# Attention's last group taken by sequences, token masks in bf16 written an eighth per group, and one counting table written beside the routed steps

## The chip, the cores and the metric

One core of a Trainium2 chip runs the whole kernel. The metric is the device time in microseconds (us) of one execution; the median of 3 runs is given, and beside it one execution that was profiled.

## The reference

Three residual blocks over x, which has 4 sequences of 256 tokens with 256 channels (1024 tokens in all):

```python
x = x + attn(layernorm(x))      # 16 heads of 128; weights are codes times scales per block of 32 rows
x = x + xattn(layernorm(x))     # the token's id picks one of 4 experts: y = (silu(h Wg) * (h Wu)) Wd, all three = ctx
x = x + ffn(layernorm(x))       # router: sigmoid(h R), top 4 of 32 experts, gated sum; plus a shared expert
```

In attention each head and sequence is softmax(q k^T / sqrt(128)) v, and the heads' outputs are projected by Wo and added to x. In xattn a token belongs to expert min(id // 3125, 3), with id clipped to 0..12499. In ffn the four chosen scores are divided by their sum.

## The kernel before

Five engines run five instruction streams that meet at semaphores. fp32 operands of matmuls are split into a high and a low part (hi, lo, both fp32r), and a product is three matmuls (lines 727 to 729): ScalarE (ACT) writes the high part of a result from PSUM, VectorE (DVE) subtracts it from PSUM and so writes the low part. GpSimd (POOL) multiplies the weight codes by their scales and writes the weights' low part (`prep`, lines 526 and 529); ACT writes the high part between the two.

**Attention** runs in 8 groups (g) of 2 heads. A group has 8 pairs: pair i is head i // 4 of the group (hp) and sequence i % 4 (b). A group is written as 8 slots, and in slot i each engine does its part for several pairs at once: TensorE (PE) does `scores` of pair i, a projection tile, `turn` (transposes) of pair i-2, `attend` of pair i-3 and a second projection tile. DVE does `maxima` of pair i (lines 1265 and 1269: the row maximum, and -scale times it, nmax), the division of pair i-1 (lines 1286 and 1289: prob), and the low parts pT_lo and oT_lo of the pairs i-2 and i-3. ACT does the exponentials of pair i (line 1096), for which it waits on nmax, and the high parts. The tiles of a slot stand in `slot_tiles` by (kind, weights, head, half or sequence): "qk" tiles project queries or keys of the group's second head, "v" tiles the values, "next" tiles the next group's first head, and "w" tiles are the output projection of a sequence for both heads of the group before, which DVE adds to x_acc (line 1244). The last group has no "next" tiles; after its 8 slots come 4 more (the drain), in each of which stands the output projection of one sequence for the last group's own two heads. `Plan` numbers all tiles.

Groups 1 to 6 are a loop on each engine; groups 0 and 7 are written out. Weights come in four chunks: H0 and H1 (queries and keys of the two heads), VC (values), WC (output). Of a group's 8 `prep` steps on POOL four multiply and four subtract.

**The second layer norm** needs x_acc of 512 tokens (a half, that is two sequences). For half 0 it stands on DVE in the drain's slot PAIRS + 2, and its parts are `statistics`, `variances`, `reciprocals`, `rows` (lines 657 to 686); ACT takes the square root (line 694), PE transposes (`ln_tensor`, line 706), and ACT and DVE split the result into hT_hi and hT_lo (lines 712 and 718).

**The routed steps** (RSTEPS = 16, 8 for each half) are the xattn experts: PE's `pre(n)` (512 columns), ACT's SiLU into gact (line 1161), POOL's multiplication of gact by the mask of the step's expert (line 595), DVE's product (line 1342), ACT's high part (1156), DVE's low part (1326), and PE's `post`, which runs 3 steps behind `pre`. The masks are [128, 4, 1024] in fp32: POOL writes them at the head of its last group (`masks`, lines 555 and 559), from the token ids.

**The router** follows (lines 1336 to 1439): third layer norm, logits on PE (927), sigmoid on ACT (1193), the top 4 on DVE, and a chain of small DVE operations that gives each token's expert tiles. Comparisons with counting tables turn numbers into one-hot arrays: iota_e (32 x 32), iota_s (128 x 32) and iota_tc (64 x 32), all fp16, which POOL writes after the last routed step (lines 598 to 604), in memory that the routed steps' operands hold until then. The shared expert's steps (gate_up, silu, product, turn, down) are interleaved. Then 64 tiles of expert work run with rows gathered by indirect DMA, and a last gather and weighted sum end the kernel.

## Time and profile before

| | us |
|---|---|
| median of 3 runs | 588.01 |
| lowest, highest | 586.92, 588.57 |
| profiled execution, its own time | 587.22 |
| profiled execution, span | 585.46 |

| engine | busy us | share of the span |
|---|---|---|
| PE | 510.1 | 87% |
| DVE | 425.8 | 73% |
| ACT | 288.2 | 49% |
| POOL | 234.2 | 40% |

The span is counted from the first recorded instruction to the last; 1.8 us of the execution lie around it. Times in rows count from the span's start. Attention takes the span up to 345 us, the routed steps run from 350 to 401 us, the router to 441 us, the experts' tiles from there to about 555 us beside the gathers, and the last gathers end it. The granted PE clock is written as 1.00 for 2.4 GHz and 0.50 for 1.2 GHz; a value between is the mean of a stretch.

### The profile page before, as it was taken

To read this page: it belongs to the slowest core of one execution; us is meant where nothing else is said; L and a number is where in the kernel's file an instruction comes from. 1 tells how busy PE (TensorE), PEld (TensorE's weight loads), DVE (VectorE), ACT (ScalarE), POOL (GpSimd) and SP (SyncE) were. 2 spreads that over 40 slices of the span, in tenths; PEclk is the share of its full clock that TensorE was granted. 3 is DMA by queue.
4 is the path that set the end of the run, shared out by engine and by line. 5 is a ranking of instruction groups with operands and counts; after the bars stand their busy time and mean duration, and the time that the engine had idled before them with its cause. 6 is when DMAs were issued, how large, how long until landed. Compare 5 with 4: busy or idle time off the path is not lost.

```text
span 585.5 us, 11617 instructions
## 1 busy us (share of the span) xinstructions
PE 510.1 (87%) x3305; PEld 452.0 (77%) x3306; DVE 425.8 (73%) x967; ACT 288.2 (49%) x785; POOL 234.2 (40%) x221
## 2 busy tenths in 40 slices
PE   6899999999999999999998779996837999999800
PEld 6688898998988989989897668896625888888600
DVE  6689988889889898898898776568685444444532
ACT  3476666556566565565654525443401444444400
POOL 3426405113133041131383004445006766777773
PEclk9999999999999999999998888999876999999955
DMA  7252212202012021020072009981101555424642
GB/s 207 73 150 53 62 22 63 56 27 63 27 37 65 14 70 46 27 63 0 0 246 77 2 15 306 277 264 37 36 2 37 152 155 148 121 82 120 197 128 87
DMA packets 60893, 52.91 MB, mean 90 GB/s; under 512 B 5545, under 2 KB 58623, under 8 KB 60800
## 3 DMA queue, kind: packets, MB, share of 16 engines
q1 hardware_dynamic: 55888, 43.97, 25.2%
q0 software_dynamic: 4704, 8.44, 5.7%
q8 instruction: 16, 0.26, 0.2%
q10 hardware_dynamic: 272, 0.13, 0.1%
q14 instruction: 13, 0.11, 0.1%
HBM read 46.21 MB, written 14.68 MB: 104 GB/s over the span
## 4 chain that ended last, share of the span: by engine, by line
PE 60%; DVE 17%; POOL 8%; issue 7%; ACT 4%; DMA 2%; DVEq 0%; POOLq 0%; ACTq 0%; SPq 0%
PE bank L727 15%; PE bank L728 14%; PE bank L729 14%; PE bank L900 7%; POOL yg L643 5%; PE bank L807 3%; PE bank L908 3%; DVE qk_lo L1257 3%; DVE rmax L1265 2%; POOL xg_last L632 2%; PE bank L1013 2%; DVE nmax L1269 2%; DVE prob L1289 2%; ACT qk_hi L1088 1%; ACT prob L1096 1%
## 5 line engine op out<-in xcount | busy, mean ns | idle before, releaser
L529 POOL TENSOR_TENSOR w_lo<-st_c,w_hi 128x512 fp32r<-128x512 f32 x32 | 41.3, 1291 | 213.7 <-ACT w_hi L1059 213.7
L1096 ACT ACTIVATE prob<-bank,nmax 128x256 f32<-128x256 f32 x128 | 59.5, 470 | 110.0 <-DVE nmax L1269 110.0
L900 PE MATMUL bank<-moe_w,xT 128*128 x256 | 67.6, 388 | 0.0
L1356 DVE TENSOR_TENSOR hid<-bank,sg 128x128 f32<-128x128 f32 x72 | 20.9, 291 | 53.1 <-ACT sg L1176 52.4
L727 PE MATMUL bank<-hT_hi,w_lo 128*128 128x512 f32 x128 | 52.9, 413 | 5.7 <-DVE qk_lo L1257 2.6
L1257 DVE SCALAR_TENSOR_TENSOR qk_lo<-bank,b_col,qk_hi 128x512 fp32r<-128x512 f32 x64 | 47.8, 747 | 12.9 <-ACT qk_hi L1088 12.0
L1265 DVE TENSOR_REDUCE rmax<-bank 128x2 f32<-128x512 f32 x64 | 43.9, 686 | 15.9 <-PE bank L729 15.3
L1289 DVE TENSOR_SCALAR prob<-prob,rinv 128x256 f32<-128x256 f32 x128 | 53.2, 457 | 2.3
L1176 ACT ACTIVATE sg<-bank 128x128 f32<-128x128 f32 x72 | 19.8, 277 | 69.7 <-PE bank L900 69.6
L728 PE MATMUL bank<-hT_lo,w_hi 128*128 128x512 f32 x128 | 50.8, 397 | 0.0
L729 PE MATMUL bank<-hT_hi,w_hi 128*128 128x512 f32 x128 | 50.4, 394 | 0.0
L1088 ACT ACTIVATE qk_hi<-bank,b_col 128x512 fp32r<-128x512 f32 x64 | 44.0, 687 | 9.8 <-PE bank L729 8.3
L900 PEld LDWEIGHTS bank<-moe_w,xT 128*128 128x128 f32 x256 | 44.9, 196 | 3.5
L1297 DVE TENSOR_TENSOR pT_lo<-bank,pT_hi 128x512 fp32r<-128x512 f32 x64 | 43.6, 681 | 3.0 <-ACT pT_hi L1122 3.0
L526 POOL TENSOR_TENSOR st_c<-st_c,st_s 128x512 f32<-128x512 f32 x32 | 41.2, 1288 | 9.1 <-DVE h_row L686 5.6
L727 PE MATMUL bank<-pT_hi,v_lo 128*128 128x256 f32 x128 | 41.9, 328 | 2.6 <-DVE pT_lo L1297 2.2
L807 PE MATMUL bank<-ident,prob 128*128 128x128 f32 x256 | 39.4, 278 | 1.8 <-DVE prob L1289 1.8
L727 PE MATMUL bank<-w_hi,oT_lo 128*128 128x256 f32 x128 | 37.2, 291 | 2.4 <-DVE qk_lo L1257 2.4
L1122 ACT CAST pT_hi<-bank 128x512 fp32r<-128x512 f32 x64 | 38.1, 595 | 2.1 <-PE bank L807 2.1
L595 POOL TENSOR_TENSOR x_in<-x_in,mask 128x512 f32<-128x512 f32 x16 | 20.9, 1307 | 44.1 <-ACT x_in L1161 44.1
L908 PE MATMUL bank<-moe_w,hidT 128*128 x128 | 38.3, 382 | 0.0
L727 PE MATMUL bank<-w_hi,hT_lo 128*128 128x256 f32 x128 | 36.5, 285 | 2.0 <-DVE qk_lo L1257 2.0
(189 smaller groups left out, 1605.1 us busy)
## 6 DMA issues: line engine op xcount, KB each, us to landing
y_dram<-ysb SPq DMA_DIRECT2D x64, 128.0 KB, 2.2
moe_w<-in_w_gate SPq DMA_DIRECT2D x8, 512.0 KB, 8.2
moe_w<-in_w_up SPq DMA_DIRECT2D x8, 512.0 KB, 7.9
moe_w<-in_w_down SPq DMA_DIRECT2D x4, 1024.0 KB, 8.4
st_c<-in_wq_codes SPq DMA_DIRECT2D x16, 128.0 KB
st_c<-in_wk_codes SPq DMA_DIRECT2D x16, 128.0 KB
st_c<-in_wv_codes SPq DMA_DIRECT2D x8, 256.0 KB
st_c<-in_wo_codes SPq DMA_DIRECT2D x8, 256.0 KB
```

The source lines that it names most:

```text
L727: pe.matmul(o, l_lo, r_hi, start=start, stop=False, skip_group_check=share)
L728: pe.matmul(o, l_hi, r_lo, start=False, stop=False, skip_group_check=share)
L729: return pe.matmul(o, l_hi, r_hi, start=False, stop=stop, skip_group_check=share)
L807: mm = pe.transpose(bP[i % 2][:, kt * S + qt * P:kt * S + qt * P + P], prob[:, i % 4, qt, kt * P:kt * P + P], ident[:, :])
L900: mm = pe.matmul(bG[n % 2][:, 0:2 * FI], xT_of(kt), w, start=kt == 0, stop=kt == KT - 1)
L908: pe.matmul(bY[n % 2][:, 0:D], hidT[:, n % 2, :], w, start=True, stop=True).then_inc(t_dn, 1)
L1088: act.activation(qk_hi[:, hp, m, n * HALF:(n + 1) * HALF], src[:, :], ACT.Identity, bias=b_col[:, bass.ds(g_h + m * H, 1)]).then_inc(a_qk, 1)
L1096: ex = act.activation(prob[:, i % 4, qt, :], bS[i % 2][:, qt * S:(qt + 1) * S], ACT.Exp, bias=nmax[:, i % 2, qt:qt + 1], scale=SCALE, accu ...
L1257: dve.scalar_tensor_tensor(out=qk_lo[:, hp, m, n * HALF:(n + 1) * HALF], in0=src[:, :], scalar=b_col[:, bass.ds(g_h + m * H, 1)], in1=qk_h ...
L1265: dve.tensor_reduce(rmax[:, i % 2, :], bS[i % 2][:, :].rearrange("p (q k) -> p q k", q=2), AX.X, ALU.max).then_inc(v_m1, 1)
L1289: sc = dve.tensor_scalar(prob[:, j % 4, qt, :], prob[:, j % 4, qt, :], rinv[:, j % 2, qt:qt + 1], None, ALU.mult)
L1297: dve.tensor_tensor(pT_lo[:, j % 2, :, :].rearrange("p a b -> p (a b)"), bP[j % 2][:, :], pT_hi[:, j % 2, :, :].rearrange("p a b -> p (a b ...
```

## The change

What it does, in the order of the program:

1. **Masks.** Their type is bf16. POOL's loop over groups is written out (8 plans), and at the end of groups 0 to 6, after the WC chunk, and at the head of group 7, stands an eighth of the masks: 4 tensor_scalar and 2 tensor_tensor operations over 128 of the 1024 tokens.
2. **Last group by sequences.** In group 7 the pairs go in the order (0,0), (0,1), (1,0), (1,1), (0,2), (0,3), (1,2), (1,3) of (head, sequence). The tiles of its slots are in another order, and the output projections of sequences 0 and 1 for the last two heads (now named with head 1) stand in slots 6 and 7; those of sequences 2 and 3 in the drain's slots PAIRS + 2 and PAIRS + 3. ACT's high part of the last WC chunk moves from slot 6 to slot 5. The second layer norm's half 0 is spread over the drain: statistics in slot PAIRS, variances in the next, reciprocals and rows in PAIRS + 2, PE's transposes and DVE's hT_lo in PAIRS + 3.
3. **One table.** iota_s has memory of its own and is written in 16 pieces of 256 elements, one behind each routed step's mask multiplication on POOL. It serves for iota_e (its first 32 values) and iota_tc (its first 64). tok_id is written with the constants in group 0.
4. **Router.** ACT loads the Sigmoid table before it waits for the logits, and silu(2) stands behind the sigmoid; DVE's product(2) stands behind the `max` operations.

```diff
+MASK_PIECE = T // G
+MASK_STEPS = 2 * 4 - 2
...
+LAST_ORDER = [(0, 0), (0, 1), (1, 0), (1, 1), (0, 2), (0, 3), (1, 2), (1, 3)]
...
+    if last:
+        return [[("qk", Q, 1, 0), ("w", W, 0, 0)],
+                [("qk", K, 1, 0), ("w", W, 0, 1)],
+                [("qk", Q, 1, 1), ("v", V, 0, 0)],
+                [("v", V, 0, 1), ("w", W, 0, 2)],
+                [("qk", K, 1, 1), ("w", W, 0, 3)],
+                [("v", V, 0, 2), None],
+                [("v", V, 0, 3), ("w", W, 1, 0)],
+                [None, ("w", W, 1, 1)]]
...
         if self.last:
-            for b in range(B):
-                self.tiles.append((PAIRS + b, ("w", W, 0, b), start + n, n, 1))
+            for i, b in ((PAIRS + 2, 2), (PAIRS + 3, 3)):
+                self.tiles.append((i, ("w", W, 1, b), start + n, n, 1))
                 n += 1
+
+    def pair_of(self, i):
+
+        if self.last and 0 <= i < PAIRS:
+            return LAST_ORDER[i]
+        return i % PAIRS // B, i % B
...
-        mask = sb("mask", [P, NROUTE, T])
+        mask = sb("mask", [P, NROUTE, T], BF16)
+        iota_s = sb("iota_s", [P, SLOTS, CH], F16)
...
-        iota_e = later("iota_e", [P, NE, CH], F16)
-        iota_s = later("iota_s", [P, SLOTS, CH], F16)
-        iota_tc = later("iota_tc", [P, TILES, CH], F16)
-        later("gap", [P, TILES, CH], F16)
+        in_tile = later("in_tile", [P, TILES, CH], F16)
+        later("gap", [P, NE + SLOTS + TILES, CH], F16)
...
-            def masks():
+            def masks(g):
 
                 pool.wait_ge(d_ids, 16)
                 per = VOCAB // NROUTE
+                sl = slice(g * MASK_PIECE, (g + 1) * MASK_PIECE)
                 for e in range(NROUTE):
-                    pool.tensor_scalar(mask[:, e, :], ids[:, :], float(per * e) if e else float(per), None,
+                    pool.tensor_scalar(mask[:, e, sl], ids[:, sl], float(per * e) if e else float(per), None,
                                        ALU.is_ge if e else ALU.is_lt).then_inc(p_mask, 1)
-                pool.wait_ge(p_mask, NROUTE)
+                pool.wait_ge(p_mask, g * MASK_STEPS + NROUTE)
                 for e in range(1, NROUTE - 1):
-                    pool.tensor_tensor(mask[:, e, :], mask[:, e, :], mask[:, e + 1, :], ALU.subtract).then_inc(p_mask, 1)
+                    pool.tensor_tensor(mask[:, e, sl], mask[:, e, sl], mask[:, e + 1, sl], ALU.subtract).then_inc(p_mask, 1)
...
+                pool.iota(tok_id[:, :].rearrange("p (k t) -> p k t", k=TOPK), pattern=[[0, TOPK], [P, NT]],
+                          base=-T, channel_multiplier=1, allow_small_or_imprecise_dtypes=True).then_inc(p_const, 1)
...
             def body(pl):
                 g = pl.g
                 if pl.last:
-                    masks()
+                    masks(g)
                 for c in ((WC,) if pl.last else (H0, VC, H1, WC)):
                     ahead = 0 if c == WC else 1
...
                         constants()
-
-            over_groups(pool, body)
-
-
-            pool.wait_ge(p_mask, 2 * NROUTE - 2)
+                if not pl.last:
+                    masks(g)
+
+            for g in range(G):
+                body(Plan(g))
+
+
+            pool.wait_ge(p_mask, G * MASK_STEPS)
             for n in range(RSTEPS):
                 half, e, ft = routed(n)
                 pool.wait_ge(a_z, n + 1)
                 pool.tensor_tensor(gact[:, n % 4, :], gact[:, n % 4, :], mask[:, e, half * HALF:(half + 1) * HALF],
                                    ALU.mult).then_inc(p_gm, 1)
-            pool.wait_ge(t_y, RSTEPS)
-            pool.iota(iota_e[:, :, :], pattern=[[1, NE], [0, CH]], base=0, channel_multiplier=0,
-                      allow_small_or_imprecise_dtypes=True).then_inc(p_many, 1)
-            pool.iota(iota_s[:, :, :], pattern=[[1, SLOTS], [0, CH]], base=0, channel_multiplier=0,
-                      allow_small_or_imprecise_dtypes=True).then_inc(p_many, 1)
-            pool.iota(iota_tc[:, :, :], pattern=[[1, TILES], [0, CH]], base=0, channel_multiplier=0,
-                      allow_small_or_imprecise_dtypes=True).then_inc(p_many, 1)
-            pool.iota(tok_id[:, :].rearrange("p (k t) -> p k t", k=TOPK), pattern=[[0, TOPK], [P, NT]],
-                      base=-T, channel_multiplier=1, allow_small_or_imprecise_dtypes=True).then_inc(p_many, 1)
-
+                some = SLOTS // RSTEPS
+                pool.iota(iota_s[:, n * some:(n + 1) * some, :], pattern=[[1, some], [0, CH]], base=n * some, channel_multiplier=0,
+                          allow_small_or_imprecise_dtypes=True).then_inc(p_many, 1)
 
...
-                    wait(pe, v_o, pl.pair(PAIRS if final else 0) - B + n + 1)
+                    wait(pe, v_o, pl.pair(LAST_ORDER.index((1, n)) if final else n - B) + 1)
...
-                hp, b = i // B, i % B
+                hp, b = pl.pair_of(i)
                 if b in (0, 2):
                     wait(pe, v_qk, pl.g * 8 + 4 * hp + (2 if b == 0 else 4))
...
-                hp, b = (i % PAIRS) // B, i % B
-                if 0 <= i < B:
+                hp, b = pl.pair_of(i)
+                if hp == 0 and 0 <= i < PAIRS:
                     wait(pe, v_v, pl.v_count(b))
...
+                    if pl.last and i == PAIRS + 3:
+                        ln_tensor(pe, 1, 0, ENDS[0])
                     for tile in pl.of_slot(i, 1):
                         proj_tile(pl, *tile)
...
-            ln_tensor(pe, 1, 0, ENDS[0])
...
-                    if (i in prep_slots and not pl.last) or (i == PAIRS - 2 and pl.last):
+                    if (i in prep_slots and not pl.last) or (i == PAIRS - 3 and pl.last):
...
+                    if pl.last and i == PAIRS + 1:
+                        ln_scalar(act, 1, 0)
 
             over_groups(act, body)
 
-            ln_scalar(act, 1, 0)
...
             hidden_copy(0, 0)
             hidden_copy(1, 1)
-            silu(2, 2)
+            fetch_table(act, ACT.Sigmoid)
             act.wait_ge(t_r, 1)
             act.activation(score[:, :, :].rearrange("p t e -> p (t e)"), bank[0][:, 0:NT * NE], ACT.Sigmoid).then_inc(a_r, 1)
+            silu(2, 2)
             silu(3, 3)
...
+                    if pl.last and i >= PAIRS:
+                        statistics, variances, reciprocals, rows = ln_vector(dve, 1, 0, x_acc)
+                    if pl.last and i == PAIRS:
+                        dve.wait_ge(v_w, 4 * G - 1)
+                        statistics()
+                    if pl.last and i == PAIRS + 1:
+                        variances()
                     if pl.last and i == PAIRS + 2:
-
-                        dve.wait_ge(v_w, 4 * G - 1)
-                        for part in ln_vector(dve, 1, 0, x_acc):
-                            part()
+                        reciprocals()
+                        rows()
+                    if pl.last and i == PAIRS + 3:
+                        ln_low(dve, 1, 0, ENDS[0])
 
...
-            ln_low(dve, 1, 0, ENDS[0])
...
-            product(2, 2)
...
             own(ins)
+            product(2, 2)
             product(3, 3)
...
-            dve.wait_ge(p_many, 1)
-            own(dve.tensor_tensor(hot[:, :, :, :].rearrange("p e k t -> p e (k t)"), iota_e[:, :, :],
+            dve.wait_ge(p_many, RSTEPS)
+            own(dve.tensor_tensor(hot[:, :, :, :].rearrange("p e k t -> p e (k t)"), iota_s[:, 0:NE, :],
...
-            dve.wait_ge(p_many, 4)
...
-            own(dve.tensor_tensor(in_tile[:, :, :], iota_tc[:, :, :], part_h[:, 0, :].unsqueeze(1).to_broadcast([P, TILES, CH]),
+            own(dve.tensor_tensor(in_tile[:, :, :], iota_s[:, 0:TILES, :], part_h[:, 0, :].unsqueeze(1).to_broadcast([P, TILES, CH]),
```

DVE's rows in the drain of the last group, from the last attention low parts to the first half's transposed rows. Before (x_acc is the output projection's sum, bn to h_row the layer norm):

```order
L1304 SCALAR_TENSOR_TENSOR oT_lo<-bank,b_col,oT_hi 128x256
L1244 TENSOR_TENSOR x_acc<-bank,x_acc 128x512
L1304 SCALAR_TENSOR_TENSOR oT_lo<-bank,b_col,oT_hi 128x256
L657 BN_STATS bn<-x_acc 128x6 x4
L662 BN_AGGR mv<-bn 128x2 x4
L664 TENSOR_SCALAR var<-mv 128x4
...
L686 TENSOR_SCALAR h_row<-x_acc,mv,rstd 128x256 x4
L1244 TENSOR_TENSOR x_acc<-bank,x_acc 128x512 x2
L718 TENSOR_TENSOR hT_lo<-bank,hT_hi 128x512 x2
```

And in the change (the same operations, L1325 for L1304, L1265 for L1244, L674 to L703 for the layer norm, L735 for L718):

```order
L674 BN_STATS bn<-x_acc 128x6 x4
L1318 TENSOR_TENSOR pT_lo<-bank,pT_hi 128x512
L1325 SCALAR_TENSOR_TENSOR oT_lo<-bank,b_col,oT_hi 128x256
L679 BN_AGGR mv<-bn 128x2 x4
L681 TENSOR_SCALAR var<-mv 128x4
L1325 SCALAR_TENSOR_TENSOR oT_lo<-bank,b_col,oT_hi 128x256
...
L703 TENSOR_SCALAR h_row<-x_acc,mv,rstd 128x256 x4
L1265 TENSOR_TENSOR x_acc<-bank,x_acc 128x512
L735 TENSOR_TENSOR hT_lo<-bank,hT_hi 128x512 x2
L1265 TENSOR_TENSOR x_acc<-bank,x_acc 128x512
```

The statistics stand ahead of the last two pairs' low parts, and one sum into x_acc has moved behind hT_lo.

POOL's rows from the end of the group loop to the gathers. Before:

```order
L555 TENSOR_SCALAR mask<-ids 128x1024 x4
L559 TENSOR_TENSOR mask<-mask 128x1024 x2
L526 TENSOR_TENSOR st_c<-st_c,st_s 128x512
L529 TENSOR_TENSOR w_lo<-st_c,w_hi 128x512
L595 TENSOR_TENSOR x_in<-x_in,mask 128x512 x16
L598 IOTA iota_e 128x1024
L600 IOTA iota_s 128x4096
L602 IOTA iota_tc 128x2048
L604 IOTA tok_id 128x32
```

And in the change, from the end of group 6 to the second routed step (the last pair of rows comes 16 times):

```order
L574 TENSOR_SCALAR mask<-ids 128x128 x4
L578 TENSOR_TENSOR mask<-mask 128x128 x2
L574 TENSOR_SCALAR mask<-ids 128x128 x4
L578 TENSOR_TENSOR mask<-mask 128x128 x2
L544 TENSOR_TENSOR st_c<-st_c,st_s 128x512
L547 TENSOR_TENSOR w_lo<-st_c,w_hi 128x512
L619 TENSOR_TENSOR x_in<-x_in,mask 128x512
L622 IOTA iota_s 128x256
```

Two pieces of the masks stand together at the head of the last group, and no table is written behind the last routed step.

ACT's rows in the router. Before (sg is the shared expert's SiLU, score the sigmoid):

```order
L1181 COPY hidT<-bank 128x128 x2
L1176 ACTIVATE sg<-bank 128x128
L1193 ACT_TABLE_LOAD
L1193 ACTIVATE score<-bank 128x256
L1176 ACT_TABLE_LOAD
L1176 ACTIVATE sg<-bank 128x128
```

And in the change:

```order
L1201 COPY hidT<-bank 128x128 x2
L715 ACT_TABLE_LOAD
L715 ACTIVATE table<-zeros 1x1
L1213 ACTIVATE score<-bank 128x256
L1196 ACT_TABLE_LOAD
L1196 ACTIVATE sg<-bank 128x128 x2
```

The load for the sigmoid stands ahead of its wait, and two SiLUs stand behind the second load where one stood.

## Rows read from the trace of the kernel before

**Rows 1.** Stretches (start:end length, busy us by engine, PEclk, DMA): group 5, group 7.

```profile
220.73:259.76 39.03, 38.36 (x273) 35.38 (x273) 34.35 (x73) 24.02 (x64) 10.13 (x8) 1.00 0.14 44
298.62:337.65 39.03, 32.68 (x224) 30.09 (x223) 32.54 (x66) 19.89 (x54) 15.20 (x7) 0.88 0.26 94
```

**Rows 2.** Timeline of DVE (start, us): nmax of slots 1 and 5, groups 6 and 7.

```profile
260.48 0.18 DVE L1269 TENSOR_SCALAR nmax<-rmax 128x2 f32<-128x2 f32 x1
...
279.13 0.17 DVE L1269 TENSOR_SCALAR nmax<-rmax 128x2 f32<-128x2 f32 x1
...
299.34 0.17 DVE L1269 TENSOR_SCALAR nmax<-rmax 128x2 f32<-128x2 f32 x1
...
322.40 0.17 DVE L1269 TENSOR_SCALAR nmax<-rmax 128x2 f32<-128x2 f32 x1
```

**Rows 3.** Timeline of DVE and POOL: the division without and beside the masks.

```profile
261.50 0.62 DVE L1289 TENSOR_SCALAR prob<-prob,rinv 128x256 f32<-128x256 f32 x2
...
295.36 11.36 POOL L555 TENSOR_SCALAR mask<-ids 128x1024 f32<-128x1024 int32 x4
...
305.71 3.61 DVE L1289 TENSOR_SCALAR prob<-prob,rinv 128x256 f32<-128x256 f32 x2
306.80 4.75 POOL L559 TENSOR_TENSOR mask<-mask 128x1024 f32<-128x1024 f32 x2
```

**Rows 4.** Groups of POOL instructions by line (busy us, mean ns, idle before).

```profile
L529 POOL TENSOR_TENSOR w_lo<-st_c,w_hi 128x512 fp32r<-128x512 f32 x32 | 41.3, 1291 | 213.7 <-ACT w_hi L1059 213.7
...
L555 POOL TENSOR_SCALAR mask<-ids 128x1024 f32<-128x1024 int32 x4 | 11.1, 2780 | 0.3
...
L547 POOL TENSOR_TENSOR x_acc<-x_in,bo_b 128x256 f32<-128x256 f32 x8 | 5.7, 747 | 0.0
```

**Rows 5.** Timeline of DVE and PE at the turn from group 5 to 6.

```profile
257.01 0.88 DVE L1289 TENSOR_SCALAR prob<-prob,rinv 128x256 f32<-128x256 f32 x2
257.14 0.36 PE L727 MATMUL bank<-w_hi,oT_lo 128*128 128x256 f32 x1 [0.37 <-DVE qk_lo L1257]
258.11 0.75 DVE L1257 SCALAR_TENSOR_TENSOR qk_lo<-bank,b_col,qk_hi 128x512 fp32r<-128x512 f32 x1 [0.23 <-ACT qk_hi L1088]
...
259.37 0.40 PE L727 MATMUL bank<-hT_hi,w_lo 128*128 128x512 f32 x1
```

**Rows 6.** Timeline of ACT and PE: drain's start, first `pre`, first `post`.

```profile
332.24 1.28 ACT L698 ACT_TABLE_LOAD   x1
...
350.22 0.80 PE L727 MATMUL bank<-hT_hi,cT_lo 128*128 128x512 f32 x1 [1.75 <-DVE hT_lo L718]
...
359.77 0.28 PE L727 MATMUL bank<-cT_hi,pT_lo 128*128 128x256 f32 x1
```

**Rows 7.** The stretch from the drain's start to the first `pre`.

```profile
332.24:350.22 17.98, 12.72 (x84) 11.37 (x82) 12.39 (x35) 6.07 (x12) 0.00 (x0) 0.78 0.01 3
```

**Rows 8.** Timeline of POOL: one routed step in the middle.

```profile
371.80 1.30 POOL L595 TENSOR_TENSOR x_in<-x_in,mask 128x512 f32<-128x512 f32 x1 [1.50 <-ACT x_in L1161]
```

**Rows 9.** Timeline of DVE, POOL and PE: layer norms two and three.

```profile
344.81 0.17 DVE L664 TENSOR_SCALAR var<-mv 128x4 f32<-128x4 f32 x1
...
402.42 4.18 POOL L600 IOTA iota_s<- 128x4096 f16 x1
404.33 2.29 DVE L664 TENSOR_SCALAR var<-mv 128x4 f32<-128x4 f32 x1
...
407.50 1.22 DVE L676 TENSOR_SCALAR nt<-nt 128x4 f32<-128x4 f32 x1
...
409.42 2.30 PE L706 MATMUL bank<-ident,h_row 128*128 128x128 f32 x8 [2.87 <-DVE h_row L686]
```

**Rows 10.** A stretch (as in rows 1) within the third norm's second transposes.

```profile
411.00:413.00 2.00, 2.00 (x9) 1.82 (x8) 0.69 (x1) 0.97 (x3) 0.00 (x0) 0.50 0.79 262
```

**Rows 11.** Timeline of PE and ACT: logits of half 1, and the second table load.

```profile
413.46 1.87 PE L927 MATMUL bank<-rwT,cw 128*128 128x32 f32 x16
...
415.76 1.28 ACT L1176 ACT_TABLE_LOAD   x1
```

24 lines of the change are left out of this document (12 added, 12 removed).

## The prediction

> **What bounds the kernel now.** I read the busy time by stretches first, then the timelines of the places that the change touches, then the groups by line for prices. In a middle attention group PE is busy for 38.36 of 39.03 us at the full clock of 2.4 GHz, so 0.67 us of the group are idle; in the last group's first 39 us it is busy for 32.68, at a mean clock of 0.88 [rows 1]. So the middle groups are bound by PE with hardly any room, and the last is bound by something else. The reader sees by what in the distance from nmax of slot 1 to that of slot 5: 279.13 - 260.48 = 18.65 us in group 6, and 322.40 - 299.34 = 23.06 in group 7, with the same tiles in between [rows 2]. The 4.4 us lie beside the masks: POOL works on them from 295.36 to 311.55, and DVE's division, which takes 0.62 us for both halves elsewhere, takes 3.61 there, each half released as a POOL instruction ends [rows 3]. The same shows in the router: `var`, 0.17 us in the second norm, starts at 404.33 and ends at 406.62, where POOL's iota_s of 4.18 us ends (406.60), and the next one behind it, nt, takes 1.22 beside the following table [rows 9]. So certain DVE operations here wait for a POOL instruction to end.
>
> **A: the masks leave the last group, -4.4.** That is the difference of the two distances. The bounds are 0 (the waits come back elsewhere, B) and -4.4.
>
> **B: what the masks cost in pieces, +2.0.** POOL's price of a piece: 747 ns for 256 elements and 1291 for 512 give 2.1 ns an element and 0.21 us fixed [rows 4]; the masks' tensor_scalar of 1024 takes 2780, so 2.5 ns an element. At 128 elements that is 0.53 us for a tensor_scalar, 0.48 for a subtraction, and 4 x 0.53 + 2 x 0.48 = 3.1 us for a piece; bf16 changes none of it, as far as rows show. All 8 pieces are 25 us instead of 16, on an engine that is busy for 10 of 39 us. They stand behind the last subtraction of a group, where the next group's slot 0 is: there POOL's weights already hold a division (0.88 instead of 0.62) and PE waits 0.37 us for DVE [rows 5]. H0's multiplication comes 3 us later, which nobody notices: POOL's next step waits long for ACT. DVE's two halves of the division can each wait for one mask instruction, 0.53 at most, on the mean some 0.3 and 0.5, against the 0.26 of now; and nmax of slot 1 may meet H0's multiplication. So DVE comes about 0.6 us later. Against this stands a slack: qk_lo ends at 258.86 and PE takes the bank it frees at 259.37, 0.5 us later [rows 5]. I put 0.13 us on each of 7 group ends, +0.9. Bounds: 0, and 3 operations by 0.53 us, 1.6 per group. In the last group two pieces stand one behind the other for some 6 us, opposite two divisions and one nmax: 5 waits of 0.3 less 0.5 of slack, +1.1, of which the new order has more need: scores of pair (1,0) now stand in slot 2 and want the keys of slot 1, whose qk_lo comes as late as the queue allows.
>
> The Trainium skill says of this (SBUF — State Buffer, section Who interferes with whom) that DVE in a two-port mode, which tensor_scalar can enter, and GpSimd exclude each other for a whole instruction, whoever comes first. That speaks against pieces: the waits become shorter, but each of 8 groups has them. The trace agrees on the lock (3.61 and 2.29 us above); by the rule taken to its end, with every such operation waiting, B is the 1.6 us per group of the bound and not my 0.13; that is the second rival.
>
> **C: more tiles in slots 5 to 7, +0.2.** Two output projections move from the drain into slots 6 and 7, one tile leaves slot 5. PE and DVE have room there; the last w_lo on POOL comes a slot earlier and no longer holds nmax of slot 7.
>
> **D: the drain, -4.1.** From the table load at 332.24, behind the last exponentials, to the first `pre` at 350.22 it is 18.0 us [rows 6]. DVE is busy for 12.39 of them, PE for 12.72 at a mean clock of 0.78 [rows 7]. Now the norm runs one behind the other after all pairs; in the change its DVE work lies between the pairs' last steps. What DVE must still do before hT_lo is the 12.39 less two of the four sums into x_acc (0.6 each, one before the exponentials and one behind hT_lo), 11.2. To that come waits that remain: some 1.5 us until the table load lets ACT write pT_hi (its 1.28 and the small activation) and some 1.2 for the square root, oT_hi and hT_hi. 13.9 instead of 18.0. PE's 12.72 us at 0.78 are 10 at the full clock, less two w tiles of 12 matmuls by 0.12 us: 7, beneath DVE's work. The new waits: PE's transposes stand ahead of the last w tile and wait for `rows`, so that w tile is late by about 1.5 us; behind it DVE's last sum, and behind that half 1's norm. That keeps its distance to half 0, so the 9.55 us from the first `pre` to the first `post` [rows 6] stay as they are. Bounds: 0 if DVE's steps wait for each other as before, and -5.5 if PE is back at full clock early.
>
> **E: no tables behind the routed steps, -3.1.** `var` falls from 2.29 to 0.17 and nt from 1.22 to 0.17 [rows 9]; both are in the row that ends in PE's transposes. The pieces cost nothing beside the routed steps: by 4.18 us for 4096 elements and 0.21 fixed a piece is 0.47 us, and POOL idles 1.50 us before each multiplication of 1.30 [rows 8]. Without that cover each would be 0.47 on the row of a step.
>
> **F: PE's clock in the router, -1.5.** PE idles 2.87 us for h_row before the transposes, which then take 2.30 us, and runs at 0.50 (1.2 GHz) after [rows 9, 10]; the half 1 logits at 413.46 are fast again, 16 in 1.87 [rows 11]. With E the idle time is gone. 4 us at the half clock would be 2 at the full one; the transposes are also paced by h_row. Bounds: 0 and -2.0.
>
> **G: sigmoid and silu, +0.3.** The logits end after the first table load now too, so loading earlier only helps if F comes true. Behind the sigmoid stand the load of 1.28 us [rows 11] and now two SiLUs, and DVE's `max_index` waits for both products: +0.3. Bounds 0 and +0.8.
>
> The other edits (tok_id early, one table for three, counts of semaphores) cost nothing: the comparisons read as many elements as before, and POOL's earlier row has room.
>
> **Sum**: -4.4 + 0.9 + 1.1 + 0.2 - 4.1 - 3.1 - 1.5 + 0.3 = -10.6 us. The profiled execution took 587.2 (span 585.5 and 1.8 around it), so 576.6. The median of the runs is 0.8 above it: **577.4 us**. The experts' tiles and gathers shift as a block.
>
> **Rivals.** (1) *The clock stays low.* The drain's matmuls become thinner over a DVE-bound stretch; if the clock falls for all of it, PE's 7 us of D become 14 and no longer lie beneath DVE's, and F stays out: 1.5 us of F and some 2.5 of D are lost, 581.4. For it: 1.2 GHz was granted within the drain and the router after such stretches [rows 7, 10]. Against it: the idle times are shorter. The Trainium skill (TensorE: Matmul & The Clock Gate, Part 1) says that the low clock is the default and that activity releases it, which speaks for this rival; this trace shows both levels, and the sum goes by the rows. (2) *The lock in each group.* The pieces hold three DVE operations per group by 0.53, and PE has no room. If half of it reaches PE, 0.8 us in 7 groups and 2 in the last, B is 7.6 instead of 2.0: 583.0. In full, with a second nmax and a third division held as well, 2.1 us for each of 8 pieces, it is 17 instead of 2.0: 592.4, slower than before. It decides the sign from (10.6 + 2.0) / 8 = 1.6 us a piece. Against it: the 0.5 us of slack and POOL's short pieces. (3) *The drain gives nothing*, since pairs, sums and norm end up waiting for each other's results in one row: D is 0, 581.5. (4) *It doesn't do what it says*: the last group is late for some other reason than POOL, so A and E are 0: 584.9. The end times that match to 0.02 us speak against it.
>
> **From cases to numbers.** The forecast has 0.60, rival 1 0.13, rival 2 0.12 at 583.0 and 0.04 beyond the sign, rival 3 0.07, rival 4 0.04. A measurement of this kernel can tell 0.3% (1.8 us) from no change. Slower is 0.04; I leave 0.03 for no change, for two rivals at once. Faster is 0.93. The forecast's own range, with the bounds of D and F, is 573.5 to 580.5; the rivals 1 to 3 take it up to 583, and 573 below.
>
> **What would show each step.** A: nmax of slots 1 to 5 of the last group about 19 us apart (20 with B). B: middle groups of 39.0 to 39.2 us; over 39.6 means rival 2. D: the first `pre` about 14 us behind the Sqrt table load; 18 means rival 3. E: `var` and nt at 0.17 in the third norm. F: a full clock at the half 1 transposes, about 1.2 us for 8. G: max_index begins 0.3 later behind the sigmoid. A middle group that grows by more than 1 us would make the forecast wrong altogether, as would a last group that keeps its 23 us.

## The result and the profile after

| | before | after |
|---|---|---|
| median, same chip, 10 runs each | 587.50 | 572.81 |
| lowest, highest | 584.96, 590.96 | 570.03, 573.92 |
| profiled execution | 587.22 | 573.2 |
| its span | 585.46 | 571.4 |

The change makes the kernel faster: the ratio is 0.974 (95% interval 0.972 to 0.977). The forecast was 577.4 with a range from 573.0; the median lies 4.6 us under the first and 0.2 under the second. Of the 4.6 us the profiled execution accounts for 3.4 (573.2, forecast 576.6). The other 1.2 come from the step from there to the median: the forecast added the 0.8 us by which the median of 3 runs lay above the profiled one before, and here the median lies 0.4 below it.

I read the profile after along the milestones that the forecast had named. First the busy time by stretches of the changed kernel (columns as in [rows 1], then DMA's share and GB/s): group 5, the last group for 39.03 us from the row maximum of its slot 1 (where the stretch of [rows 1] starts too), the Sqrt table load to the first `pre`, `pre` to the first `post`, and the half 1 transposes to the sigmoid.

```profile
220.90:259.83 38.93, 38.27 (x274) 35.40 (x273) 34.27 (x74) 24.01 (x64) 13.12 (x15) 1.00 0.15 44
298.56:337.59 39.03, 35.85 (x264) 33.98 (x263) 31.51 (x80) 21.53 (x58) 5.59 (x9) 0.93 0.26 94
327.66:342.51 14.85, 11.67 (x62) 9.78 (x62) 11.09 (x34) 6.07 (x12) 0.00 (x0) 0.77 0.00 1
342.51:350.78 8.27, 7.40 (x35) 5.26 (x35) 6.15 (x23) 3.77 (x7) 3.30 (x5) 1.00 0.80 217
397.52:401.98 4.46, 4.46 (x33) 3.81 (x33) 1.87 (x6) 2.58 (x7) 0.00 (x0) 1.00 0.36 119
```

A middle group takes 38.93 us where it took 39.03, although POOL is busy for 13.12 in it instead of 10.13: six mask instructions more (and the start of the next group's first multiplication), and not one that PE feels. The last group has PE at 35.85 of 39.03 instead of 32.68.

The timeline of the changed kernel at the places of [rows 2, 3 and 5]: POOL's piece at the turn from group 5 to 6 with what DVE does beside it, then the last group.

```profile
256.37 2.41 POOL L574 TENSOR_SCALAR mask<-ids 128x128 bf16<-128x128 int32 x4
257.07 0.64 DVE L1310 TENSOR_SCALAR prob<-prob,rinv 128x256 f32<-128x256 f32 x2
257.20 0.36 PE L744 MATMUL bank<-w_hi,oT_lo 128*128 128x256 f32 x1 [0.37 <-DVE qk_lo L1278]
259.64 1.30 POOL L544 TENSOR_TENSOR st_c<-st_c,st_s 128x512 f32<-128x512 f32 x1
260.54 0.42 DVE L1290 TENSOR_SCALAR nmax<-rmax 128x2 f32<-128x2 f32 x1
264.10 1.29 POOL L547 TENSOR_TENSOR w_lo<-st_c,w_hi 128x512 fp32r<-128x512 f32 x1 [3.16 <-ACT w_hi L1077]
...
298.69 1.76 POOL L574 TENSOR_SCALAR mask<-ids 128x128 bf16<-128x128 int32 x3
299.28 0.17 DVE L1290 TENSOR_SCALAR nmax<-rmax 128x2 f32<-128x2 f32 x1
300.16 0.81 DVE L1310 TENSOR_SCALAR prob<-prob,rinv 128x256 f32<-128x256 f32 x2
304.71 0.62 DVE L1310 TENSOR_SCALAR prob<-prob,rinv 128x256 f32<-128x256 f32 x2
318.02 0.17 DVE L1290 TENSOR_SCALAR nmax<-rmax 128x2 f32<-128x2 f32 x1
```

The division at the turn takes 0.64 us where it took 0.88: H0's multiplication (`st_c`), which held it, now stands 3.4 us later and holds nmax of slot 1 instead, 0.42 for 0.18, until 260.94, where it ends. PE's wait of 0.37 us is the old one. (The view ends within the second piece: it has four tensor_scalar, as the first.) In the last group the division beside this piece takes 0.81, the next one 0.62 where [rows 3] had 3.61, and nmax of slots 1 and 5 stand 318.02 - 299.28 = 18.74 us apart where it was 23.06.

POOL's groups of instructions by line in the changed kernel (answering [rows 4]):

```profile
L619 POOL TENSOR_TENSOR x_in<-x_in,mask 128x512 f32<-128x512 f32 x16 | 18.8, 1175 | 41.0 <-ACT x_in L1181 41.0
L574 POOL TENSOR_SCALAR mask<-ids 128x128 bf16<-128x128 int32 x32 | 17.4, 542 | 2.6
...
L578 POOL TENSOR_TENSOR mask<-mask 128x128 bf16<-128x128 bf16 x16 | 6.5, 430 | 0.7
L622 POOL IOTA iota_s<- 128x256 f16 x16 | 6.0, 373 | 0.0
```

The prices were estimated as 0.53, 0.48 and 0.47 us and are 0.54, 0.43 and 0.37.

Timeline of ACT, PE and DVE in the drain and in the router of the changed kernel (answering [rows 6, 9 and 11]):

```profile
327.66 1.28 ACT L715 ACT_TABLE_LOAD   x1
329.65 0.69 DVE L1318 TENSOR_TENSOR pT_lo<-bank,pT_hi 128x512 fp32r<-128x512 f32 x1 [1.74 <-ACT pT_hi L1140]
331.50 0.47 ACT L1149 ACTIVATE oT_hi<-bank,b_col 128x256 fp32r<-128x256 f32 x1 [1.04 <-PE bank L746]
336.75 0.47 ACT L1149 ACTIVATE oT_hi<-bank,b_col 128x256 fp32r<-128x256 f32 x1 [0.50 <-PE bank L746]
337.26 0.48 DVE L1325 SCALAR_TENSOR_TENSOR oT_lo<-bank,b_col,oT_hi 128x256 fp32r<-128x256 f32 x1 [1.25 <-ACT oT_hi L1149]
341.08 1.29 DVE L735 TENSOR_TENSOR hT_lo<-bank,hT_hi 128x512 fp32r<-128x512 f32 x2 [0.44 <-ACT hT_hi L729]
342.51 0.47 PE L744 MATMUL bank<-hT_hi,cT_lo 128*128 128x512 f32 x1
...
395.47 0.17 DVE L681 TENSOR_SCALAR var<-mv 128x4 f32<-128x4 f32 x1
396.52 0.17 DVE L693 TENSOR_SCALAR nt<-nt 128x4 f32<-128x4 f32 x1
397.52 1.60 PE L723 MATMUL bank<-ident,h_row 128*128 128x128 f32 x8
399.72 1.28 ACT L715 ACT_TABLE_LOAD   x1
401.98 0.38 ACT L1213 ACTIVATE score<-bank 128x256 f32<-128x256 f32 x1 [0.76 <-PE bank L945]
```

`var` and nt are at 0.17, PE no longer waits for h_row, and the sigmoid's table is loaded 1.0 us before the sigmoid starts. Put together, from the same milestones in both traces (`hot` is the router's first one-hot comparison; the 0.7 us from the row maximum to nmax of slot 1 and the 6.6 us behind the last sum are the same in both and left out):

| stretch | before | after | difference | the forecast's step |
|---|---|---|---|---|
| to the row maximum of slot 1, last group | 298.62 | 298.56 | -0.06 | B, groups: +0.9 |
| nmax of slot 1 to slot 5, last group | 23.06 | 18.74 | -4.32 | A -4.4, B +1.1 |
| nmax of slot 5 to the Sqrt table load | 9.84 | 9.64 | -0.20 | C +0.2 |
| table load to the first `pre` | 17.98 | 14.85 | -3.13 | D -4.1 |
| first `pre` to first `post` | 9.55 | 8.27 | -1.28 | D 0 |
| first `post` to the half 1 transposes | 49.65 | 46.74 | -2.91 | E -3.1 |
| half 1 transposes to the sigmoid | 5.94 | 4.46 | -1.48 | F -1.5 |
| sigmoid to `hot` | 4.44 | 4.64 | +0.20 | G +0.3 |
| `hot` to the first expert matmul | 27.29 | 27.18 | -0.11 | 0 |
| first expert matmul to the last gather's start | 87.51 | 87.78 | +0.27 | 0 |
| last gathers and sum | 44.26 | 43.17 | -1.09 | 0 |
| sum | | | -14.11 | -10.6 |

The last row is not the change's: over the traces of this study it lies between 42.7 and 44.7 us, for kernels with the same text there. The sum up to the gathers is -13.0.

### The profile page after: what moved, and what is told of

It is laid out like the page before. It is cut to its first block, busy times and chain, and to the rows that moved or that the text cites. A ratio compares the mean times of both kernels' runs of the same rounds, so it can differ in the third digit from the quotient of the medians.

```text
span 571.4 us, 11616 instructions
## 1 busy us (share of the span) xinstructions
PE 506.1 (89%) x3305; PEld 449.1 (79%) x3306; DVE 416.3 (73%) x967; ACT 287.6 (50%) x786; POOL 236.4 (41%) x276
## 4 chain that ended last, share of the span: by engine, by line
PE 57%; DVE 18%; POOL 8%; issue 7%; ACT 6%; DMA 2%; DVEq 0%; POOLq 0%; ACTq 0%; SPq 0%
PE bank L744 13%; PE bank L745 12%; PE bank L746 12%; PE bank L918 8%; POOL yg L660 5%; DVE rmax L1286 3%; DVE qk_lo L1278 3%; PE bank L926 3%; DVE nmax L1290 3%; PE bank L824 3%; ACT qk_hi L1106 2%; ACT prob L1114 2%; POOL xg_last L649 2%; PE bank L1031 2%; DVE pT_lo L1318 2%
## 5 line engine op out<-in xcount | busy, mean ns | idle before, releaser
L1310 DVE TENSOR_SCALAR prob<-prob,rinv 128x256 f32<-128x256 f32 x128 | 46.1, 402 | 2.3
L639 POOL DMA_INDIRECT xg<-h_dram,src x32 | 32.2, 1005 | 13.8 <-issue 7.3
L744 PE MATMUL bank<-qk_hi,qk_lo 128*128 128x256 f32 x128 | 36.6, 286 | 0.8 <-DVE qk_lo L1278 0.8
```

The lines of the kernel that those rows point to most:

```text
L744: pe.matmul(o, l_lo, r_hi, start=start, stop=False, skip_group_check=share)
L1310: sc = dve.tensor_scalar(prob[:, j % 4, qt, :], prob[:, j % 4, qt, :], rinv[:, j % 2, qt:qt + 1], None, ALU.mult)
```

## The experiments

Each ratio is to runs of the kernel before on the same chip, whose medians were 587.1 to 588.0. Milestones are read in one profiled execution each.

### The masks whole, all else changed

```diff
-                sl = slice(g * MASK_PIECE, (g + 1) * MASK_PIECE)
+                sl = slice(0, T)
...
-                pool.wait_ge(p_mask, g * MASK_STEPS + NROUTE)
+                pool.wait_ge(p_mask, NROUTE)
...
-                if not pl.last:
-                    masks(g)
```

> The changed kernel with the masks written whole (bf16, 1024 tokens an instruction) at the head of the last group again. Theory (a POOL instruction holds DVE's divisions and nmax until it ends, so long ones in the last group cost and short ones don't): nmax of slots 1 to 5 of the last group go back from 18.7 to about 23 us apart, and the time is 4 to 5 us above the changed kernel (about 577). Rival (the gain of the last group is from the bf16 type or from the new order of pairs): the distance stays under 20 us and the time within 1 us of the changed kernel. If the pieces cost something in groups 0 to 6 unseen, nmax of slot 1 of the last group comes earlier than 299.28.

576.62 us, ratio 0.982 (0.977 to 0.986). Its timeline of DVE in the last group:

```profile
298.51 0.17 DVE L1288 TENSOR_SCALAR nmax<-rmax 128x2 f32<-128x2 f32 x1
...
304.86 3.39 DVE L1308 TENSOR_SCALAR prob<-prob,rinv 128x256 f32<-128x256 f32 x2
...
320.81 0.17 DVE L1288 TENSOR_SCALAR nmax<-rmax 128x2 f32<-128x2 f32 x1
```

The division is held again, 3.39 us, and the two nmax stand 22.30 apart, 3.56 more than in the change and 0.76 less than before. Between the load and `hot` nothing differs from the change (78.93 us against 78.96). So what the pieces are worth there lies in these four slots, and neither bf16 (this kernel has it) nor the new order of pairs takes the hold away. Its groups 0 to 6 take 271.06 us in all from nmax of slot 1 in group 0 to that in group 7, the change's 270.75: the pieces cost nothing there.

### The pieces alone, in the kernel before

```diff
-            def masks():
+            def masks(g):
...
+                sl = slice(g * MASK_PIECE, (g + 1) * MASK_PIECE)
...
+                if not pl.last:
+                    masks(g)
...
-            over_groups(pool, body)
+            for g in range(G):
+                body(Plan(g))
```

(masks stay fp32, the pairs in the old order)

> The kernel before with one edit: the masks in eight pieces (still fp32), one per group. Theory: nmax of slots 1 to 5 of the last group 18.7 us apart instead of 23.06, the groups before unchanged at 39.0, so 4 to 4.5 us faster than before (about 583). Rival of my prediction (pieces cost 0.13 us in each group and 1.1 in the last): 2.4 us faster. Rival (order or bf16 make the gain): no faster.

584.16 us, ratio 0.993 (0.990 to 0.996). nmax of slots 1 and 5 are 18.70 apart, the middle groups 38.92 long, and nmax of slot 7 is at 326.09 for 330.59: 4.5 us earlier, 4.36 of them between the two nmax, which is the whole of step A, without the new order and without bf16. The gain in the last group is the pieces' own. At the end of the span 3.8 of it are left; most of the rest is lost again from the table load to the first `pre` (18.35 for 17.98), from there to the first `post` (9.71 for 9.55) and from the transposes to the sigmoid (6.07 for 5.94).

### POOL's loop written out, nothing else

```diff
-            over_groups(pool, body)
+            for g in range(G):
+                body(Plan(g))
```

> The kernel before with POOL's loop over the groups written out and nothing else. With the loop, groups take 39.03 us, without it 38.92 with pieces and 38.93 without. Theory (the writing out gives this 0.1): 38.93 per group, span 0.5 us shorter up to the last group. Rival (it is something else in those kernels): 39.03.

588.25 us in its one run (the kernel before: 587.12), so no difference that one run can tell. Its middle groups take 38.93 us: the 0.10 us that the changed kernel is shorter in them come from the loop's text, and against this kernel the pieces cost 0.00 us a group. nmax of slots 1 and 5 are 22.77 apart, as before within 0.3.

### The masks written twice

```diff
+                for r in range(2):
-                for e in range(NROUTE):
+                    for e in range(NROUTE):
...
+                    pool.wait_ge(p_mask, (2 * g + r + 1) * MASK_STEPS)
```

> The changed kernel with each piece of the masks written twice (6.4 us of POOL per group). With four times, groups took 46.6 us and the trace showed ACT waiting 8 us for H0's multiplication, which stands behind the pieces on POOL. Theory (the price of the pieces is their place in POOL's queue ahead of H0's multiplication, which has 2.5 us to spare in the changed kernel): with 3.2 us more, ACT waits 0.5 to 1 us for it per group, groups of 39.3 to 40.2 us. Rival (the holds of DVE are the price, growing with the number of pieces): ACT never waits for st_c, and DVE's divisions and nmax in slots 0 and 1 take over 1 us more.

576.11 us in its one run. A group takes 39.44 us, 0.51 more than in the change. What the first piece did for nothing costs half a microsecond the second time. The timeline behind the turn from group 5 to 6 shows where (POOL, ACT, DVE):

```profile
262.42 2.41 POOL L575 TENSOR_SCALAR mask<-ids 128x128 bf16<-128x128 int32 x4
...
265.81 1.29 POOL L544 TENSOR_TENSOR st_c<-st_c,st_s 128x512 f32<-128x512 f32 x1
267.14 0.62 ACT L1079 CAST w_hi<-st_c 128x512 fp32r<-128x512 f32 x1 [1.28 <-POOL st_c L544]
...
267.90 1.29 POOL L547 TENSOR_TENSOR w_lo<-st_c,w_hi 128x512 fp32r<-128x512 f32 x1 [0.80 <-ACT w_hi L1079]
267.92 0.47 ACT L1116 ACTIVATE prob<-bank,nmax 128x256 f32<-128x256 f32 x1 [0.16 <-DVE nmax L1292]
...
268.62 2.03 DVE L1312 TENSOR_SCALAR prob<-prob,rinv 128x256 f32<-128x256 f32 x2
```

It is not the piece that holds DVE. Beside its own four tensor_scalar the division of that slot takes 0.76 instead of 0.62. But H0's multiplication (`st_c`) starts 3.5 us later against the group than in the change, ACT waits 1.28 us for it before w_hi, and `w_lo`, which waits for w_hi, comes 1.2 us later than in the change. So it and the POOL instruction behind it stand beside the division of slot 2, which takes 2.03 us, where the change has 0.93 for it. ACT's wait by itself costs nothing here: the exponentials behind w_hi start 0.03 us after their nmax has ended. DVE has no idle time from this division to the next nmax, and the 0.5 us appear there, between nmax of slots 2 and 3 (5.21 us for 4.64). The mark of the theory came (ACT waits for `st_c`) and that of the rival did not: the divisions and nmax of slots 0 and 1 take no longer than in the change. But the last link is one that neither named, a hold of DVE, by the weights' instructions and not by the masks'. In the change ACT starts w_hi 2.4 us after the multiplication has ended (263.31 and 260.94): that was the slack, and one more piece is more than it.

### The masks written four times

The same edit with `range(4)`.

> The changed kernel with each piece of the masks written four times (12.4 us of POOL per group instead of 3.1, same instructions). Theory (a piece costs nothing because each instruction holds DVE for at most 0.5 us and DVE is 0.5 us ahead of PE; four times as many stand opposite the operations of slots 0 to 2): middle groups of 39.3 to 40.5 us instead of 38.93, some 2 to 10 us slower in all. Rival (only the length of one instruction matters, not their number): middle groups within 0.1 us of 38.93, time within 1 us of the changed kernel.

622.28 us, ratio 1.059 (1.056 to 1.062): slower. Groups 1 to 6 take 45.6 to 47.5 us, on the mean 46.5, some 7.6 more than in the change. The waits of one group (engine, line, what for: total, times, longest):

```profile
ACT prob L1116 <- DVE nmax L1292: 14.0, 8, 2.7
ACT w_hi L1079 <- POOL st_c L544: 8.0, 1, 8.0
DVE qk_lo L1280 <- ACT qk_hi L1108: 7.5, 4, 6.4
PEld bank L746 <- DVE qk_lo L1280: 5.9, 2, 5.4
PE bank L746 <- DVE qk_lo L1280: 5.9, 3, 5.2
```

Once a group ACT waits 8.0 us for `st_c`, DVE behind it 6.4 for qk_hi, PE behind that 5.2. PE's clock is no longer full either: its mean in two such groups is 0.96 and 0.93, where the change has 1.00. The theory (four times as many instructions opposite DVE's, groups of 39.3 to 40.5 us) missed by far, and so did its rival (38.93). More pieces make the kernel slower than before, as the second rival of the prediction said, but by their place in POOL's row and not by what each of them holds.

### The last group by heads again

```diff
-LAST_ORDER = [(0, 0), (0, 1), (1, 0), (1, 1), (0, 2), (0, 3), (1, 2), (1, 3)]
+LAST_ORDER = [(0, 0), (0, 1), (0, 2), (0, 3), (1, 0), (1, 1), (1, 2), (1, 3)]
...
                     if pl.last and i == PAIRS + 2:
-                        reciprocals()
-                        rows()
+                        dve.wait_ge(v_w, 4 * G - 1)
+                        for part in ln_vector(dve, 1, 0, x_acc):
+                            part()
```

(and with it the old tiles, all four w tiles in the drain, and the norm's other parts behind it)

> The changed kernel with the last group in the old order (pairs by heads, four output projections and the whole norm in the drain), masks, table and router as changed. Theory: from the Sqrt table load to the first routed matmul 18 us again instead of 14.9, and 9.5 instead of 8.3 from there to the first post: about 4.5 us slower than the changed kernel (577). Rival (the drain gives nothing by itself and the gain is the masks' absence): within 1 us of it.

579.54 us, ratio 0.987 (0.982 to 0.992). Its stretches, load to `pre` and `pre` to `post`:

```profile
327.58:345.79 18.21, 12.95 (x85) 11.60 (x83) 12.39 (x35) 6.07 (x12) 0.00 (x0) 0.78 0.01 4
345.79:355.45 9.66, 9.66 (x34) 7.09 (x35) 6.88 (x23) 4.61 (x8) 4.51 (x6) 0.73 1.12 298
```

Both are those of before (17.98 and 9.55). So the order and the norm are worth 3.36 + 1.39 = 4.8 us between the load and the first `post`, and the second part, for which step D had 0, is theirs too.

### The new order, the norm in one piece

```diff
-                    if pl.last and i == PAIRS:
-                        dve.wait_ge(v_w, 4 * G - 1)
-                        statistics()
-                    if pl.last and i == PAIRS + 1:
-                        variances()
                     if pl.last and i == PAIRS + 2:
-                        reciprocals()
-                        rows()
+                        dve.wait_ge(v_w, 4 * G - 1)
+                        for part in ln_vector(dve, 1, 0, x_acc):
+                            part()
```

> The changed kernel with the pairs by sequences, but the second norm's half 0 in one piece in the drain's slot PAIRS + 2, behind the last pair's low part, as before (ACT's square root moves with it). By heads the drain cost 4.6 us more. Theory (the order makes it possible, the spreading takes it: statistics and variances, 1.9 us of DVE, and the wait for the square root then stand behind all pairs): 1 to 2.5 us slower than the changed kernel. Rival (spreading is worth nothing, DVE's order gives all): within 0.5 us. Other rival (all of the 4.6 is from the spreading): 4 us slower or more.

575.47 us, ratio 0.980 (0.977 to 0.983). The same two stretches:

```profile
326.93:344.13 17.20, 11.84 (x62) 9.93 (x61) 11.45 (x34) 6.17 (x12) 0.00 (x0) 0.80 0.00 0
344.13:352.46 8.33, 7.42 (x37) 5.29 (x35) 6.21 (x23) 3.76 (x7) 3.30 (x5) 1.00 0.86 218
```

This parts the gain. The order alone takes the first stretch from 18.21 to 17.20, which is the DVE work that left it (12.39 to 11.45), and the second from 9.66 to 8.33, where PE now has its full clock (0.73 to 1.00). The spreading takes the first stretch on to 14.85 at nearly the same DVE work: of the 2.35 us 0.36 are DVE's work, and the rest are waits that now have the norm in them.

### The table written behind the routed steps

```diff
-                some = SLOTS // RSTEPS
-                pool.iota(iota_s[:, n * some:(n + 1) * some, :], pattern=[[1, some], [0, CH]], base=n * some, channel_multiplier=0,
+            pool.wait_ge(t_y, RSTEPS)
+            pool.iota(iota_s[:, :, :], pattern=[[1, SLOTS], [0, CH]], base=0, channel_multiplier=0,
```

> The changed kernel with iota_s written in one instruction of 4096 elements behind the last routed step, as before (one table instead of three). Theory: var of the third norm waits for its end again (2.3 us instead of 0.17), the half 1 transposes come 2.1 us later, PE idles longer and falls to the half clock for them (another 1.4 us): 2 to 3.6 us slower than the changed kernel. Rival (the late tables were covered, and the gain there is from something else): within 0.5 us.

576.04 us, ratio 0.980 (0.974 to 0.985). Its timeline, POOL, DVE and PE:

```profile
392.40 4.18 POOL L622 IOTA iota_s<- 128x4096 f16 x1 [5.30 <-PE bank L746]
395.41 1.20 DVE L681 TENSOR_SCALAR var<-mv 128x4 f32<-128x4 f32 x1
398.35 2.29 PE L723 MATMUL bank<-ident,h_row 128*128 128x128 f32 x8 [0.73 <-DVE h_row L703]
```

`var` ends at 396.61, where the table ends (396.58). PE waits again, 0.73 us, and the stretch from the transposes to the sigmoid, 6.23 us, is at a mean clock of 0.73 instead of 4.46 at 1.00. One table in the way costs 0.9 us ahead of the transposes and 1.77 behind their start, where the clock is low in part: step F hangs on step E and on no edit of its own.

### The router as it was

```diff
-            fetch_table(act, ACT.Sigmoid)
+            silu(2, 2)
             act.wait_ge(t_r, 1)
...
-            silu(2, 2)
```

(and `product(2, 2)` back ahead of the third norm's last copies)

> The changed kernel with the router's order as before: silu(2) and its product ahead of the sigmoid, no early load of the Sigmoid table. Theory of the prediction (edit costs 0.3 behind the sigmoid and gains nothing before it): 0.2 to 0.3 us faster than the changed kernel, which only the trace tells. Rival (at the full clock the logits come early enough that the table load of 1.28 us is bare): sigmoid up to 0.8 us later, 0.5 us slower.

571.56 us, ratio 0.972 (0.969 to 0.975), the change's own within the intervals. From the transposes to the sigmoid it is 4.45 us here too, from the sigmoid to `hot` 4.45 for 4.64. The early load gives nothing and the second SiLU costs 0.19 us: step G's mechanism, a little smaller.

### Matmuls that keep PE awake before the experts

20 matmuls ahead of the one-hot product and 10 ahead of the first expert transposes, their result unused:

```diff
+            for i in range(20):
+                pe.matmul(bank[3][:, 0:P], ident[:, :], ident[:, :], start=True, stop=True)
```

> The changed kernel with 20 matmuls of 128 columns into an unused PSUM bank while DVE builds the one-hot arrays, and 10 more while POOL gathers the first rows. Nothing waits for them but PE itself. Theory (PE stands at the half clock from 417.7 to 438.2 because it idles there, so the 32 matmuls of the one-hot product take 3.72 us and the first experts' tiles run slow): the 32 take 1.9 to 2.2 us, and the time falls by 2 to 3 us (570). Rival (the clock follows something that these matmuls don't change, or they come in PE's own way): no gain, or up to 1 us slower.

571.45 us, ratio 0.972 (0.970 to 0.975). And with 31 and 18 of them, on the router as it was:

> The changed kernel with the router's old order and with 31 extra matmuls before the one-hot product and 18 before the first gathered rows. With 20 and 10 the first batch ended at 420.4, PE idled 3.0 us and the one-hot product still took 3.72 us at the half clock. Theory (the idle time decides): with the idle time under 1 us the 32 matmuls of the one-hot product take about 1.9 us, the experts' tiles start at the full clock, and from the start of in_slot to the last gather's start it is 2 to 3 us less than the 102.35 of the changed kernel. Rival (the clock is given by something else): 3.72 us again, less than 1 us gained.

572.33 us, ratio 0.974 (0.971 to 0.976). The changed kernel itself, unchanged, on the same chip:

> The changed kernel itself, beside the other one on the same chip: 572.8 and a ratio of 0.974 to the kernel before, within 0.3%. Its second trace shows how far distances move between executions: under 0.1 us up to the experts' tiles, and up to 1.5 us in the last gathers.

571.94 us, ratio 0.973 (0.971 to 0.976). Stretches of the first filled kernel, the idle time before the one-hot product and the product:

```profile
420.46:423.50 3.04, 0.00 (x0) 0.00 (x0) 3.01 (x5) 0.00 (x0) 0.00 (x0) 0.94 0.00 0
423.50:427.27 3.77, 3.77 (x33) 3.77 (x34) 0.65 (x5) 0.00 (x0) 0.00 (x0) 0.50 0.00 0
```

Of the second, the one-hot product and the experts' tiles:

```profile
422.77:426.53 3.76, 3.76 (x33) 3.76 (x34) 0.65 (x5) 0.00 (x0) 0.00 (x0) 0.92 0.02 4
433.31:519.54 86.23, 86.05 (x474) 72.67 (x475) 38.53 (x110) 41.86 (x156) 61.64 (x68) 1.00 0.41 122
```

And of the changed kernel (its first profile):

```profile
423.98:427.74 3.76, 3.76 (x33) 3.76 (x34) 0.64 (x3) 0.00 (x0) 0.00 (x0) 0.50 0.00 0
433.80:521.58 87.78, 87.78 (x475) 74.03 (x475) 38.22 (x109) 41.89 (x156) 62.22 (x69) 0.98 0.41 122
```

In the first filling the clock is down again by the time the product starts, after 3.04 us without a matmul; in the second it holds until the last 0.6 us of the product. The product takes 3.76 us at a clock of 0.92 and at 0.50, so keeping PE busy ahead of it buys nothing, and the theory of 1.9 us missed in both kernels. The experts' tiles, which then start at the full clock, gain 0.9 us (86.91) in the first kernel and 1.6 in the second, where kernels without the filling spread from 87.2 to 88.1. In the second 0.6 of it are lost again: the unused matmuls stand ahead of the first transposes, and the first expert matmul comes 10.54 us behind the product's start where it is 9.91 in the control. From the start of in_slot to the last gather's start it is 101.51 us for 102.35, so less than 1 us gained, the mark of the rival. In the medians nothing is left: 572.33 against 571.94. No version of this study is faster than the changed kernel by more than the runs can tell.

## Why the prediction was right or wrong

- **What bounds the kernel** was right: PE in the middle groups, a POOL instruction beside a DVE one in the last group and the router.
- **A** came as forecast: 4.32 us in the four slots, shown to be the masks' alone by their pieces in the kernel before.
- **B** is the term that failed, forecast at +2.0 and measured at 0: the groups 0 to 6 are no longer than before (-0.06), by 0.00 a group against the loop written out, and the last group's distance is 18.74 and not 20. What was wrong is the size of the holds. It gave the two halves of a division beside a piece waits of 0.3 and 0.5 us, as if DVE had to wait for whatever short instruction runs; the division beside a piece takes 0.64 and 0.81 for 0.62. The 0.26 us of H0's multiplication, which the text had taken off, did go away (0.88 to 0.64), and nmax of slot 1 did meet that multiplication, as it feared (0.18 to 0.42). These two cancel, so DVE comes no later where the text had 0.6. The sentence that nobody notices that multiplication's delay was true for one piece and by 2.4 us only. That delay is the real price of a piece, as the kernels with two (+0.5 us a group) and four (+7.6) show. The second rival's point of decision, 1.6 us of holds a piece, was therefore aimed at the wrong quantity: what decides is POOL's detour ahead of H0's multiplication, 3.3 us for one piece, which leaves ACT 2.4 us of slack, less than a second piece takes.
- **C** was +0.2, measured -0.2. From nmax of slot 5 to that of slot 7 it is 0.2 longer (8.40 for 8.19), as forecast; but nmax of slot 7 takes 0.17 for 0.58, since `w_lo`, one slot earlier, now holds that of slot 6 (0.48), which the text had seen in part and not priced.
- **D** was forecast at -4.1 in the first stretch and 0 in the second; measured -3.13 and -1.28. That the two together come to -4.4 is luck: both parts were off, in opposite directions. DVE's work in it was right (11.2, measured 11.09). The waits were 1.0 too small: 3.8 us and not 2.7. The text had 1.5 behind the table load, measured 1.74, and 1.2 for the square root, oT_hi and hT_hi together, where `oT_lo` alone waits 1.25 for ACT and `hT_lo` another 0.44; 0.3 are small gaps. ACT in its turn waits for PE there (1.04 and 0.50 us), in a stretch where PE's mean clock is 0.77. PE's own part, put at 7 us at the full clock, was too small as well: 11.67 us busy at 0.77 are 9.0. The clock is more than half of the miss: in the profiles of the two kernels with unused matmuls, whose text is the same up to the router, the mean clock of this stretch is 0.88, the longest wait of `oT_lo` 0.64, and the stretch 14.32 and 14.23 us.
- **D, second stretch.** "The 9.55 us stay as they are" was wrong: with PE at 1.00 instead of 0.74 they are 8.27. The kernel with the norm in one piece shows that the order of the pairs does this and the spreading of the norm doesn't. The traces also show where the low level lies. Before, it is granted from about 331 to 338 us and, after PE's waits of 1.58 and 1.75 us for the norm, again from 348.4 to 355.2, which is half of the second stretch. In the change it is granted from 332.2 to 339.1 only. In the kernel with the norm in one piece it comes a second time too, behind a wait of 3.06 us, but from 340.0 to 343.4, over the transposes and the w tile that now stands between them and the first `pre` at 344.13. That this w tile, in the place of PE's wait, is what keeps the clock up is argued; no run moves it alone.
- **E** (-3.04 between the two transposes) and **F** (-1.48) came as forecast. F's size was right but its mark was not: the transposes take 1.60 us at the full clock and not 1.2, paced by h_row as the text feared; 0.7 us of the gain lie in them and 0.8 in what stands behind them.
- **G** was +0.3, measured +0.20; the first index operation starts 2.46 us behind the sigmoid where it was 2.27.
- **Beyond the steps**: of the 3.5 us between the sum and the profile, B is 2.0, the second stretch of D 1.3, C 0.4 and the last gathers' own spread 1.1; against them stand 1.0 of D's first stretch and 0.3 in the rest, the routed steps and the experts' tiles above all.
- **Rivals.** The clock rival had one level right: the load-to-`pre` stretch is at 0.77, and a part of D is missing. But F is there, and PE is faster behind `pre`. The lock in each group, at half or in full, is refuted for one piece. The drain gave 4.4 us, so the third falls, and A and E came in full, so the fourth falls too.
- **The range** was not what its text says: D's and F's lower bounds take 1.4 and 0.5 us off 577.4 and give 575.5, and only with B at its bound of 0 does the sum come to the 573.5 that it states. B did come out at 0. What took the median below 573.0 stood in no bound: D's second stretch (1.3), C (0.4), the last gathers (1.1) and the step from the profiled execution to the median (1.2), while the room for D and F was not used. The 0.2 us by which it was missed are less than the runs differ by (570.03 to 573.92); the 4.6 us to the point forecast are not.

## What to carry to other kernels

Work that is hung behind a queue's last job can cost twice: by what it holds while it runs, and by how much it delays the next job of that queue. Here the second decided: one piece was free and left 2.4 us of slack, a second cost 0.5 us a group, and four cost 7.6. So read the slack of the next consumer of that engine (here ACT's `w_hi`, two engines away from PE) before choosing how many pieces to write. Cut long instructions of POOL that stand beside short ones of DVE on the path, and count the holds that go away with those that come.

## What the runs showed of the hardware

- Beside POOL's tensor_scalar of 2.8 us the two halves of a division take 3.39 to 3.61 us for 0.62; beside four of 0.54 us in a row 0.64 at the turn and 0.81 in the last group, so 0.02 and 0.19 more. The Trainium skill (SBUF — State Buffer, section Who interferes with whom) has DVE's two-port operations and GpSimd shut each other out: whichever issues first keeps the other waiting for its whole instruction; the long ones, and the multiplication whose end at 260.94 is also nmax's, agree with it. For the short ones the same rule gives 0.54 us an operation as the most, worked out from their length as an estimate; what these traces show is far under it.
- bf16 changes little in the pieces: four tensor_scalar in a row take 2.41 us in bf16 and in fp32, the two subtractions 0.82 and 0.88. The routed steps' multiplication by a bf16 mask is shorter, 1175 ns for 1307.
- The one-hot product's 32 weight loads take 3.48 us, 109 ns each, with the granted clock at 0.50 and at 0.92, and the product's 32 matmuls with them 3.72.
- The clock: where the experts' tiles start at the low level, they take 87.8 us, and 86.9 and 86.2 where they start at the full one; with the full clock from the first `pre` to the first `post` this stretch takes 8.27 us for 9.55.
